# Banded-attention queries in two halves of 256 tokens around the last turnings of norm 2

## The diff under test

In blocks 0 to 6 the queries are made in sixteen parts, as they already were in the last block: parts 0 to 7 for the block's first 256 tokens, 8 to 15 for the rest. The first eight stand after the statistics and normalising of tiles 2 and 3 and ahead of their turnings, in TensorE's order right after the down products; the other eight follow the turnings. The assumed TensorE times of these items change, and a query is no longer split into two pieces between visits. Both halves read the same four weight buffers, which stay held until the second half has read them. The row `r` stays whole in blocks 0 to 6.

```diff
 def dense_items(b):
-    for kind, i in (("a2", 2), ("a2", 3), ("b2", 2), ("b2", 3), ("t2", 2), ("t2", 3)):
-        out.append((1.4, (kind, b, i)))
-    out += [(1.8, ("q", b, o)) for o in range(8)]
+    out += [(0.1, (kind, b, i)) for kind, i in (("a2", 2), ("a2", 3), ("b2", 2), ("b2", 3))]
+    out += [(0.9, ("q", b, o)) for o in range(8)]
+    out += [(0.5, ("t2", b, 2)), (0.5, ("t2", b, 3))]
+    out += [(0.9, ("q", b, o)) for o in range(8, 16)]
 def tensor_time(kind, b, i):
-    if kind in ("a1", "b1", "t1") or kind in ("a2", "b2", "t2") and i > 1:
+    if kind in ("a1", "b1", "t1"):
         return 1.0
-    if kind in ("q", "r") and b == LAST:
+    if kind == "q" or kind == "r" and b == LAST:
         return 0.9
-SPLIT = ("g", "u", "y", "q", "v", "z")
+SPLIT = ("g", "u", "y", "v", "z")
 def loads_of(kind, b, i):
     if kind == "q":
-        return [LOADS * b + L_QK + i // 2]
+        return [LOADS * b + L_QK + i % 8 // 2]
 # scalar_program
         elif kind == "q":
-            o, lo, n = (i, 0, 512) if b < LAST else (i % 8, i // 8 * 256, 256)
-            if b == LAST and i == 0:
+            h0 = i % 8 * 512 + i // 8 * 256
+            if i == 0:
                 wait_filled(a, G, ("y", b, 11))
-            if b == LAST and i == 8:
+            if i == 8:
                 wait_filled(a, G, ("y", b, 23))
-            a.activation(out=G.h[:, o * 512 + lo:o * 512 + lo + n], in_=F[:, 0:n], func=AF.Identity,
-                         bias=G.cq[:, o:o + 1], scale=1.0 / 512.0).then_inc(freed, 1)
+            a.activation(out=G.h[:, h0:h0 + 256], in_=F[:, 0:256], func=AF.Identity,
+                         bias=G.cq[:, i % 8:i % 8 + 1], scale=1.0 / 512.0).then_inc(freed, 1)
 # tensor_program
-    def scored(b, load, half, w0, u, part):
+    def scored(b, load, half, w0, u):
+        for dc in range(8):
+            mm = t.matmul(G.F[u.bank][:, 0:256], weights(load)[:, w0 + dc * 128:w0 + dc * 128 + 128],
+                          turned(b, half, dc), start=dc == 0, stop=dc == 7)
+        mm.then_inc(G.pf, 1)
         elif kind == "q":
-                    for n in range(4) if b < LAST else (i // 4, i // 4 + 1):
+            if i % 8 == 0:
+                for n in (i // 4, i // 4 + 1):
                     wait_freed(t, G, ("t2", b, n))
...
         elif kind == "s":
-            wait_freed(t, G, ("q", b, 8 * half + 7))
+            wait_freed(t, G, ("q", b, 8 * half + 7 if b == LAST else 15))
```

More of the change, by code:

```diff
@@ L200, in tensor_time @@
     return {"pt": 0.5, "t1": 0.5, "t2": 0.5, "t3": 0.5, "pr": 1.8, "pc": 4.0, "g": 1.8, "u": 1.8,
-            "y": 1.8, "q": 1.8, "r": 1.8, "v": 1.8, "o": 0.65, "z": 1.8}.get(kind, 0.0)
+            "y": 1.8, "r": 1.8, "v": 1.8, "o": 0.65, "z": 1.8}.get(kind, 0.0)
 def placed(rest, visits):
@@ L929, in down, with turned @@
                 mm.then_inc(G.pf, 1)
[L931 to L936, removed]
+    def turned(b, half, dc):
+        k0 = (4 * b + 2 * half) % 6 * 128
+        return G.kl[:, dc, k0:k0 + 256]
     def product(n, u):
@@ L964, in bias_products, with row @@
         mm.then_inc(G.pf, 1)
-    def scored(b, load, half, w0, u, part):
[L968 to L976, removed]
+    def scored(b, load, half, w0, u):
[3 more added lines that the diff above has]
+        mm.then_inc(G.pf, 1)
+    def row(b, halves, u):
         for dc in range(8):
             p = 32 * (dc % 4)
-            for keys, lo, hi in turned(b, dc) if half is None else ((turned(b, dc)[half][0], 0, 256),):
-                mm = t.matmul(G.F[u.bank][p:p + 32, lo:hi], G.wtk[:, dc, :], keys,
-                              start=dc < 4 and lo == 0, stop=dc > 3 and hi == (512 if half is None else 256),
+            for half in halves:
+                lo = 256 * (half - halves[0])
+                mm = t.matmul(G.F[u.bank][p:p + 32, lo:lo + 256], G.wtk[:, dc, :], turned(b, half, dc),
+                              start=dc < 4 and lo == 0, stop=dc > 3 and half == halves[-1],
                               tile_position=(0, p))
@@ L1058, in tensor_program @@
         elif kind == "r":
-            if b == LAST:
-                for n in (2 * i, 2 * i + 1):
+            for n in (2 * i, 2 * i + 1) if b == LAST else range(4):
+                wait_freed(t, G, ("t2", b, n))
+            wait_free(t, G, u)
+            row(b, (i,) if b == LAST else (0, 1), u)
+        elif kind == "q":
+            if i % 8 == 0:
+                for n in (i // 4, i // 4 + 1):
                     wait_freed(t, G, ("t2", b, n))
+            wait_weights(t, G, loads[0])
             wait_free(t, G, u)
[L1063 to L1066, removed]
-                    for n in range(4) if b < LAST else (i // 4, i // 4 + 1):
[L1068 to L1071, removed]
+            scored(b, loads[0], i // 8, 1024 * (i % 2), u)
         elif kind == "v":
```

## The computation

```python
def _L0_attn_ref(x, bv_q, bv_k, bv_v):        # 16 heads of 64, causal
    Q, K, V = x_h * sign(bv_q), x_h * sign(bv_k), x_h * sign(bv_v)
    attn = where(causal, sigmoid(einsum(Q, K) * SCALE * 4.0), 0.0)
    return einsum(attn, V)
def _L0_ffn_ref(x, w_gate, w_up, w_down):     # hidden 3072, int weights / 127
    return (silu(x @ w_gate.T) * (x @ w_up.T)) @ w_down.T
def _L1_attn_ref(x, W_qkv, b_qkv, ln_w, ln_b):  # no softmax, band of 256 tokens
    q, k, v = split(x @ W_qkv + b_qkv, 3)
    out = (q @ k.T / sqrt(C * 256) * band_mask) @ v
    return _layer_norm(out, ln_w, ln_b)
def _L1_ffn_ref(x, packed_weight, weight_scale, bias):   # ternary weights, x rounded to 8 bits
    return x_dq @ w.T + bias

x = x + _L0_attn_ref(_layernorm(x)); x = x + _L0_ffn_ref(_layernorm(x))
x = x + _L1_attn_ref(_layernorm(x)); x = x + _L1_ffn_ref(_layernorm(x))
```

## Baseline

| what | before |
|---|---|
| time, median of 3 (lowest to highest) | 2445.41 us (2442.37 to 2529.04) |
| span of the profiled execution, slowest of 8 cores (all cores) | 2436.0 us (2417.8 to 2436.0) |
| TensorE busy | 2238.6 us, 92%, 13202 matmuls |
| VectorE, ScalarE, GpSimd busy | 1225.4 us (50%), 1239.2 us (51%), 310.7 us (13%) |
| mean granted TensorE clock, die 0 and die 1 | 0.974, 0.974 |
| chain that ended last | PE 75%, DVE 9%, DMA 7%, issue 6%, ACT 2% |

### Profiler output for the unedited kernel

The page is one execution under the profiler, slowest core; times in us unless marked ns, Lnnn a source line. Parts: engine busy times, 40 slices in busy tenths (PEclk is TensorE's granted clock), DMA queues, the critical chain, the costliest instruction groups (busy, mean ns, idle before and its releaser), DMA issues.

```text
span 2436.0 us, 44896 instructions; the slowest of 8 cores (2417.8 to 2436.0 us)
## 1 busy us (share of the span) xinstructions
PE 2238.6 (92%) x13202; PEld 937.4 (38%) x13202; DVE 1225.4 (50%) x2307; ACT 1239.2 (51%) x1517; POOL 310.7 (13%) x327
## 2 busy tenths in 40 slices
PE   4888889998999989998999989999999999999986
PEld 2433333334443334333333334333333333344443
DVE  5544557534683446635365343562435642337546
ACT  3223234333554346554676656776677777652012
POOL 3110122102120111102011020110110100201012
PEclk9889989999999999999999999999999999999998
DMA  9999877785467743476334673336752345523684
GB/s 181 196 174 175 269 176 165 162 275 184 121 177 202 266 149 110 130 240 219 113 114 138 226 234 118 109 120 192 254 163 96 122 161 179 184 74 119 200 269 165
DMA packets 143634, 421.34 MB, mean 173 GB/s; under 512 B 15600, under 2 KB 27888, under 8 KB 143088
## 3 DMA queue, kind: packets, MB, share of 16 engines
q1 hardware_dynamic: 130272, 364.98, 46.0%
q0 software_dynamic: 13136, 53.48, 13.6%
HBM read 410.01 MB, written 58.72 MB: 192 GB/s over the span
## 4 chain that ended last, share of the span: by engine, by line
PE 75%; DVE 9%; DMA 7%; issue 6%; ACT 2%; POOL 1%; DVEq 0%; SPq 0%; ACTq 0%; POOLq 0%
PE F L899 20%; PE F L925 12%; PE S L860 10%; PE O L876 9%; PE F L909 8%; PE F L970 5%; DMA w<-wgu 4%; PE F L884 2%; PE S L899 2%; DMA wb<-w 2%; ACT at L781 2%; DMA w<-wb 2%; DVE st L1110 1%; PE F L990 1%; PE F L889 1%
## 5 line engine op out<-in xcount | busy, mean ns | idle before, releaser
L781 ACT ACTIVATE at<-S 128x1024 bf16<-128x1024 f32 (+3 forms) x1152 | 1034.1, 952 | 769.1 <-PE S L860 767.4
L899 PE MATMUL F<-fq,w 128*128 128x512 bf16 x2784 | 668.1, 385 | 27.4 <-DMA w<-wgu 22.6
L899 PEld LDWEIGHTS F<-fq,w 128*128 128x128 bf16 x2784 | 254.5, 99 | 392.9 <-issue 132.1
L925 PE MATMUL F<-w,h 128*128 128x512 bf16 x1440 | 342.3, 381 | 13.5 <-DMA w<-wb 10.7
L860 PE MATMUL S<-qh,kv 64*128 64x512 bf16 (+1 forms) x2240 | 332.6, 369 | 17.7 <-ACT at L781 11.1
L717 POOL TENSOR_TENSOR rs<-ve,half 128x1 f32<-128x1 f32 x160 | 103.4, 647 | 1639.7 <-DVE ve L1115 1632.1
L876 PE MATMUL O<-at,kv 128*64 128x512 bf16 (+1 forms) x2240 | 283.1, 373 | 9.9 <-DVE at L1245 8.1
L1335 DVE SCALAR_TENSOR_TENSOR sg<-F,sg 128x512 f32<-128x512 f32 x175 | 120.8, 690 | 282.0 <-ACT sg L812 277.5
L925 PEld LDWEIGHTS F<-w,h 128*128 128x128 bf16 x1440 | 129.4, 98 | 198.0 <-issue 64.8
L812 ACT ACTIVATE sg<-F 128x512 f32<-128x512 f32 x175 | 105.1, 601 | 164.1 <-PE F L899 156.6
L876 PEld LDWEIGHTS O<-at,kv 128*64 128x64 bf16 x2240 | 105.2, 110 | 178.5 <-issue 122.2
(11 more groups left out here) (177 smaller groups left out, 1782.8 us busy)
## 6 DMA issues: line engine op xcount, KB each, us to landing
w<-wb SPq DMA_DIRECT2D x400, 512.0 KB, 4.4
kv<-kvd SPq DMA_DIRECT2D x280, 256.0 KB, 3.4
w<-wgu POOLq DMA_DIRECT2D x60, 512.0 KB, 9.8
w<-ad SPq DMA_DIRECT2D x36, 512.0 KB, 4.3
XOUT<-x SPq DMA_DIRECT2D x32, 512.0 KB, 5.4
x<-XIN SPq DMA_DIRECT2D x28, 512.0 KB, 7.1
wb<-w SPq DMA_DIRECT2D x28, 512.0 KB, 7.7
wb<-wd POOLq DMA_DIRECT2D x12, 512.0 KB, 43.5
```

The source lines that it names most:

```text
L781: a.activation(out=G.at[g % ATS][:, :, 0:n], in_=G.S[g % 2][:, :, 0:n], func=AF.Sigmoid, scale=0.5).then_inc(G.sa, 1)
L899: mm = t.matmul(G.F[u.bank][:], weights(load)[:, w0 + dc * 128:w0 + dc * 128 + 128], G.fq[:, dc, :], start=dc == 0, stop=dc == 7)
L925: mm = t.matmul(G.F[u.bank][:], G.h[:, h0:h0 + 128], weights(load)[:, j * 512:j * 512 + 512], start=n % 6 == 0 and j == 0, stop=n % 6 == 5 ...
```

## Timing with the edit

Change in run time: +0.9%.

The kernel became slower: the ratio to the time before is 1.009, with a 95% interval from 1.0071 to 1.011. The median is 2465.59 us beside 2445.41 us, some 20 us more. The ratios, and the times told with the experiments, leave out the executions in which the cores of one die ran at a lower clock; each of these two medians has one such execution among five.

A forecast was written before the change was run, and what follows sets the result against it. The prediction took TensorE, busy for 92% of the span, to bound the kernel. It summed 37 + 16 - 8 - 4 - 2 = 39 us gained, and predicted 2406 us, between 2386 and 2436.

The forecast's parts named there:

- the sum: Over seven blocks' query stages: 37 us idle plus 16 slow matmuls, less 8 last copy, 4 halving, 2 weights: 39 us gained.
- with the attention visits among them that about covers VectorE's chain: After the last down product: eight half queries, 8.6 us of work, plus attention visits about cover VectorE's residual addition, statistics and normalising.
- most blocks run it without a gap: TensorE, busy 92% of the span, bounds the kernel and runs without a gap in most blocks, except where the change touches.
- the two waits: Turnings wait for normalised tiles, queries for the turnings' copies: 44.5 us over the span, some 37 in the seven changed blocks.
- the 37 us of the sum: Idle TensorE time at the two waits, after the last down product in seven blocks, all on TensorE's path.
- The wait for the last copy: Ahead of query 8, the wait that stays after the change: 1.16 us or so a block, 8 us in all.
- The slow matmuls after a gap: First queries after the idle time run slowly, some 3 us a block; about 16 us in seven blocks, counted as gain.
- Halving the queries: 512 columns cost two matmuls' 268 ns for one's 255; 4 us added in the five blocks with 320 whole ones.
- The rival that did not come: Four query weights held in the ring of five make value weights late while turnings still wait: about 2458 us; no separate chance.
- The 2 us that the sum allowed for weights: An allowance of 2 us for weights, subtracted from the forecast gain.

## Review

### Why the prediction was wrong

The change was forecast 39 us faster and measured 20 us slower. The main cause is the new assumed times that came with the half queries: set alone, with whole queries, they make the kernel some 35 us slower, while the halves without them make it some 11 us faster. Beside it stands the order of VectorE's work. Below, the query stage is the stretch from the addition of a block's last down product to its last query's eviction, in blocks 0 to 6.

**The step left out of the sum: the new spacing of all other work.** The assumed times of the norm and its turnings were cut, and they place every other item. With whole queries in their old place and these times alone changed, the kernel took 1.0145 times as long (1.0114 to 1.0175), some 35 us more; with the halves and the old times 0.9955 (0.9931 to 0.9978). Against the same new times the halves gain about 13 us (1.0145 to 1.009). So the spacing is what turned a gain into a loss. It acts in two places. Outside the query stage TensorE's idle time rose from 121 to 150 us, and it is 148 to 150 us in all three kernels with the new times, with halves or whole queries, and 125 and 131 us in the two with halves and the old times. Some 21 of the 28 us, on balance, are waits for VectorE. The largest new one is of gate and up products for VectorE's product into `h`, from none to 11.4 us; all but 0.2 us of it stands between the last band scores and norm 3's last rounding of blocks 0 to 4, and its longest pieces are 3.04 and 2.80 us with the halves and with whole queries alike. By the program's order, 33 gate and up products now lie beside the banded sums and norm 3 of blocks 0 to 5 (first sum to last output product), where 35 lay, so VectorE's work there is pressed against less TensorE work; in blocks 0 to 2 of the kernel before, VectorE was already busy for 74 to 81% of the stretch from the last band scores to norm 3's last rounding. That this is how each of those waits arises was not tried singly. In the query stage itself attention visits that had filled part of the gap were taken out (514 attention matmuls stood in it before, 392 with whole queries and the new times): whole queries with the new times leave 54.6 us idle there, with the old times 41.9 us.

**The step that failed inside the stage: "with the attention visits among them that about covers VectorE's chain. What stays is the wait for the last copy".** This is the claim that eight half queries, put ahead of the two last turnings, would run while VectorE normalises the last two token tiles. Idle time in the stage was to fall from about 37 to 8 us; counted with the waits for ScalarE it went from 41.9 to 39.0 us. The turnings did stop waiting (24.5 us to none in the stage). But in one block, of the eight half queries only three could run at once: the next needed a PSUM bank that held a turning of a later block's keys, and the copy that frees it stood behind both tiles' norm on VectorE, and TensorE waited 5.79 us. In four blocks such waits cost 20.7 us, in two more the wait for the scaling of attention queries, behind the same norm, 8.8 us. With those two kinds of VectorE work put ahead of the norm, the stage's idle time fell to 19.5 us and the time to 0.9952 of before, 34 us less than the change, at the same new spacing. The page *PSUM — Partial Sum Buffer* of the Trainium skill, section "Engine vs sequencer instructions", says that VectorE's queue is strictly first in, first out; the trace agrees, the copy of a turning that ended at about 868.3 started at 875.49.

**The reading that was too narrow: "most blocks run it without a gap", but for the place of the change.** Before the change TensorE stood idle for 42 us in the query stage and for 121 us outside it, 54 of them after the first such stage had begun. The idle time that grew lay in the part that the sum did not look at.

**What held.** The idle time at the two waits was 37.4 us in the stage (24.5 for normalised tiles, 12.9 for their copies), as the 37 us of the sum. The wait for the last copy, put at 8 us, was 6.6 us. The covering itself works: with the copies ahead of the norm, in one block, eight half queries and the attention work among them ran from 849.99 to 859.6 us, and VectorE's chain ended at 858.1.

**What was mis-sized.** The slow matmuls after a gap were to give back 16 us. They gave 7.7 us in the stage (the time that is neither idle nor needed by the matmuls at full clock fell from 32.8 to 25.1 us) and this time rose by about as much elsewhere. The gaps remained: in the 5 us after the 5.79 us gap the mean granted clock was 0.64 of full speed, between the levels of 1.2 and 2.4 GHz, and 24 query matmuls took 4.38 us; with the copies ahead it was 1.00 and 24 took 2.78 us. Halving the queries was to cost 4 us; at full clock a matmul starts 109 ns after the last at 256 columns and 216 ns at 512, so 320 of them split cost 0.6 us. The means of 134 and 255 ns had slow matmuls in them. In the Trainium skill, *TensorE: Matmul & The Clock Gate*, section "Wait — 56ns, not 53.3ns?", a warm matmul takes its columns at 2.4 GHz and about 2.5 ns more; the trace agrees (109 and 216 ns).

**The rival that did not come.** Four weight buffers held through both halves were to make the value weights late by several microseconds in each block: the value products waited 1.8 us for weights over the whole kernel (1.2 us before), and the queries 0.5 us in the stage. The halves in the old order, with the same held buffers, were faster than before. The 2 us that the sum allowed for weights came from no run.

### What to carry to other kernels

An assumed time in a list scheduler is part of the change: when an item's cost is edited to place one stage, everything that is spaced by the sum moves, so time the new costs with the old work and the new work in the old order before judging the idea. When work is brought forward to fill a wait, follow what it needs on its own account: here a free PSUM bank, which VectorE, working in order, released only after the very chain that the work was to cover. Put the short copies that others wait for ahead of a long chain on that engine: here this took 34 us off.

### What the runs showed that was not expected

The last normalising of the pair takes 2.75 us where the first takes 0.81 us, before and after alike (2.86 and 0.80 us before), in microseconds in which GpSimd adds a bias to a tile of the same size; that is 2 us of VectorE's chain. One block of the kernel after:

```profile
871.49 0.81 DVE L1116 TENSOR_SCALAR xnt<-x,mv,rs 128x1024 bf16<-128x1024 f32 x1
...
872.68 2.33 POOL L739 TENSOR_TENSOR x<-x,c_lnb 128x1024 f32<-128x1024 f32 x1
...
872.82 2.75 DVE L1116 TENSOR_SCALAR xnt<-x,mv,rs 128x1024 bf16<-128x1024 f32 x1 [0.51 <-POOL rs L718]
```

That GpSimd is the cause was not tried.

Two matmul orders that differ only in where idle time falls also differ in clock: the time in the query stage that is neither idle nor needed at full clock was 32.8 us before, 25.1 us after and 16.5 us with the copies ahead, without a matmul being changed between the last two (the change, and the same with the copies ahead of the norm).
